# Products of the identity in TensorE's waiting times, in a kernel of attention and MLP layers

### What does this kernel compute?

```python
x = x + tanh(g_xattn[0]) * attention0(layernorm(x), ctx, mask)   # 16 heads, with projections
x = x + tanh(g_ffn[0])   * mlp0(layernorm(x))                    # gelu, on the better half of 128 rows
x = x + tanh(g_xattn[1]) * attention1(layernorm(x), ctx, ctx)    # 8 heads, no projections
x = x + tanh(g_ffn[1])   * mlp1(layernorm(x))                    # silu gate, weights lut[idx]
```

### What does the change do?

TensorE's list gets 223 steps `hold_*`, with 1083 products in all. Each multiplies the 128x128 identity by itself into the first 128 columns of `pa`, `pf` or `pg`, at points where that bank is not in use; nobody reads the result. The last number of a step is how many products it holds. Each step first waits on a semaphore that says the bank's last contents were taken. The order of all other steps is the same on every engine. The branches `scale0`, `scale2` and `scale3` are added to VectorE's steps too, but its list names none of them.

```diff
--- before
+++ after
@@ -124,49 +124,75 @@
...
-        query0.0.0-1 key0.0.0-1 value0.0.0-1 lut.0.0-10 query0.1.0-1 lut.0.11-14 key0.1.0-1 lut.0.15 value0.1.0-1 lut.0.16-17 max0.0.0-1 lut.0.18-19
-        max0.0.2-5 lut.0.20 max0.0.6-7 lut.0.21 max0.0.8-11 lut.0.22 max0.0.12 lut.0.23 max0.0.13-15 turnmax0.0 lut.0.24-29 exp0.0 lut.0.30-31
-        query0.2 exp0.0.1 lut.0.32-36 exp0.0.2 pv0.0 query0.2.1 lut.0.37 exp0.0.3 lut.0.38-40 exp0.0.4 lut.0.41-43 exp0.0.5 lut.0.44 pv0.0.1 exp0.0.6
...
-        pv1.6 turn3.5 exp1.6.3 up3.5.0-1 exp1.6.4-5 up3.5.2-3 exp1.6.6 pv1.6.1 up3.5.4-5 exp1.6.7 max1.7 pv1.6.2 max1.7.1 up3.5.6 max1.7.2 up3.5.7
-        max1.7.3 pv1.6.3 max1.7.4 up3.5.8 max1.7.5 up3.5.9 max1.7.6-7 up3.5.10-11 turnmax1.7 down3.5.0-8 exp1.7 down3.5.9-11 exp1.7.1-4 pv1.7.0-1
-        turn3.6 exp1.7.5-6 up3.6.0-1 exp1.7.7 up3.6.2-3 pv1.7.2-3 up3.6.4-11 down3.6.0-11 turn3.7 up3.7.0-11 down3.7.0-11""",
+        query0.0 hold_spare.0.5 query0.0.1 hold_spare.0.2 key0.0.0-1 hold_spare.0.2 value0.0.0-1 hold_spare.0.4 lut.0.0-10 query0.1.0-1 lut.0.11-14
+        key0.1.0-1 lut.0.15 value0.1.0-1 lut.0.16-17 hold_spare.0.6 max0.0.0-1 lut.0.18-19 max0.0.2 hold_spare.0.3 max0.0.3 hold_spare.0.5 max0.0.4
+        hold_spare.0.5 max0.0.5 lut.0.20 max0.0.6 hold_spare.0.5 max0.0.7 lut.0.21 max0.0.8 hold_spare.0.5 max0.0.9 hold_spare.0.5 max0.0.10
+        hold_spare.0.5 max0.0.11 lut.0.22 max0.0.12 lut.0.23 max0.0.13 hold_spare.0.4 max0.0.14 hold_spare.0.5 max0.0.15 hold_spare.0.8 hold_spare.0.4
+        turnmax0.0 lut.0.24-29 exp0.0 lut.0.30-31 query0.2 exp0.0.1 lut.0.32-36 exp0.0.2 pv0.0 query0.2.1 lut.0.37 exp0.0.3 lut.0.38-40 exp0.0.4
+        lut.0.41-43 exp0.0.5 lut.0.44 pv0.0.1 exp0.0.6 lut.0.45-47 exp0.0.7 pv0.0.2 lut.0.48 exp0.0.8 lut.0.49 pv0.0.3 exp0.0.9 lut.0.50-51 exp0.0.10
...
+        hold_mlp0.1.2 turnmax0.3 hold_mlp0.1.8 hold_mlp0.1.8 hold_mlp0.1.7 values1.1 rank.2 max1.1.7 pick.2 hold_value1.1.8 turnmax1.1 up2.2.0-3
+        exp0.3 hold_shift1.1.8 hold_shift1.1.4 exp0.3.1 up2.2.4-7 hold_shift1.1.1 exp0.3.2 pv0.3 hold_shift1.1.8 hold_shift1.1.2 query0.5.0-1 exp0.3.3
+        down2.2.0-3 hold_query0.5.3 exp0.3.4 pv0.3.1 hold_query0.5.8 hold_query0.5.5 turn3.0 exp0.3.5 down2.2.4-6 hold_query0.5.2 exp0.3.6 down2.2.7
+        up3.0 hold_query0.5.4 exp0.3.7 up3.0.1 spread.2.0-1 hold_query0.5.2 exp0.3.8 pv0.3.2 up3.0.2-3 pv0.3.3 hold_query0.5.4 exp0.3.9
+        hold_query0.5.1 up3.0.4 hold_query0.5.5 exp0.3.10 up3.0.5 pv0.3.4 exp0.3.11 hold_query0.5.5 up3.0.6 hold_query0.5.5 exp0.3.12 pv0.3.5
+        hold_query0.5.2 exp0.3.13 up3.0.7 hold_query0.5.8 exp0.3.14 hold_query0.5.2 pv0.3.6 exp0.3.15 up3.0.8 hold_query0.5.4 pv0.3.7 hold_query0.5.8
...
+        up2.7.4-5 max1.6.4 up2.7.6-7 down3.4.0-2 max1.6.5 down3.4.3-5 max1.6.6 down2.7.0-3 max1.6.7 down2.7.4-7 hold_value1.6.4 turnmax1.6
+        spread.7.0-1 down3.4.6-11 hold_shift1.6.8 hold_shift1.6.7 exp1.6 values1.7 hold_mlp0.7.6 exp1.6.1 hold_mlp0.7.8 exp1.6.2 pv1.6 hold_mlp0.7.8
+        hold_mlp0.7.8 hold_mlp0.7.8 hold_mlp0.7.5 turn3.5 exp1.6.3 up3.5.0-1 exp1.6.4 hold_mlp0.7.8 hold_mlp0.7.2 exp1.6.5 up3.5.2-3 hold_mlp0.7.1
+        exp1.6.6 pv1.6.1 up3.5.4-5 hold_mlp0.7.7 exp1.6.7 max1.7 pv1.6.2 max1.7.1 up3.5.6 max1.7.2 up3.5.7 hold_mlp0.7.1 max1.7.3 pv1.6.3 max1.7.4
+        hold_mlp0.7.2 up3.5.8 hold_mlp0.7.5 max1.7.5 up3.5.9 hold_mlp0.7.2 max1.7.6 hold_mlp0.7.4 max1.7.7 hold_mlp0.7.3 up3.5.10-11 hold_mlp0.7.7
+        turnmax1.7 down3.5.0-8 hold_mlp0.7.8 hold_mlp0.7.7 exp1.7 down3.5.9-11 exp1.7.1-2 hold_mlp0.7.6 exp1.7.3 hold_mlp0.7.4 exp1.7.4 pv1.7.0-1
+        hold_mlp0.7.8 hold_mlp0.7.8 hold_mlp0.7.5 turn3.6 exp1.7.5-6 up3.6.0-1 exp1.7.7 hold_mlp0.7.5 up3.6.2-3 pv1.7.2-3 up3.6.4-5 hold_mlp0.7.6
+        up3.6.6-7 hold_mlp0.7.6 up3.6.8-9 hold_mlp0.7.6 up3.6.10-11 hold_mlp0.7.6 down3.6.0-11 hold_mlp0.7.8 hold_mlp0.7.8 hold_mlp0.7.8 hold_mlp0.7.8
+        hold_mlp0.7.8 hold_mlp0.7.8 hold_mlp0.7.8 hold_mlp0.7.1 turn3.7 up3.7.0-11 hold_shift1.7.2 down3.7.0-11""",
...
@@ -842,6 +868,36 @@
+                elif name == "hold_start":
+                    pe.wait_ge(weights_loaded, 16 * 7)
+                    hold(pa, k)
+                elif name == "hold_spare":
+                    pe.wait_ge(weights_loaded, 16 * 7)
+                    hold(pf, k)
+                elif name == "hold_mlp0":
+                    pe.wait_ge(mlp0_added, p + 1)
+                    hold(pf, k)
+                elif name == "hold_mlp1":
+                    pe.wait_ge(mlp1_added, p + 1)
+                    hold(pg, k)
+                elif name == "hold_query0":
+                    pe.wait_ge(q_taken, p + 1)
+                    hold(pa, k)
+                elif name == "hold_key0":
+                    pe.wait_ge(k_taken, p + 1)
+                    hold(pa, k)
+                elif name == "hold_value0":
+                    pe.wait_ge(values_ready[0], p + 1)
+                    hold(pa, k)
+                elif name == "hold_value1":
+                    pe.wait_ge(values_ready[1], p + 1)
+                    hold(pa, k)
+                elif name == "hold_shift0":
+                    pe.wait_ge(shift_ready[0], p + 1)
+                    hold(pa, k)
+                elif name == "hold_shift1":
+                    pe.wait_ge(shift_ready[1], p + 1)
+                    hold(pa, k)
                 elif name == "down3":
                     if k == 0:
                         pe.wait_ge(silu_ready, OC * (p + 1))
@@ -850,6 +906,11 @@
                               wd[0:OM[o], o, :], start=o == 0, stop=o == OC - 1)
                     if k == NB * OC - 1:
                         last.then_inc(down_ready, 1)
+
+            def hold(bank, n):
+
+                for _ in range(n):
+                    mm(bank[:, 0:128], ident[:, :], ident[:, :])
...
@@ -1078,6 +1139,22 @@
                     if k == 0:
                         dve.wait_ge(attention_added[0], p + 1)
                     stats(1, x1, p, k)
+                elif name == "scale0":
+                    if p > 0:
+                        dve.wait_ge(q_projected, 2 * p)
+                    scale(0, xin[p % 3], xn0, p)
+                elif name == "scale2":
+                    dve.wait_ge(tokens_picked, p + 1)
+                    if p > 0:
+                        dve.wait_ge(q_split[1], 2 * p)
...
```

More of the change, by code:

```diff
@@ L126 @@
     "pe": """
-        query0.0.0-1 key0.0.0-1 value0.0.0-1 lut.0.0-10 query0.1.0-1 lut.0.11-14 key0.1.0-1 lut.0.15 value0.1.0-1 lut.0.16-17 max0.0.0-1 lut.0.18-19
-        max0.0.2-5 lut.0.20 max0.0.6-7 lut.0.21 max0.0.8-11 lut.0.22 max0.0.12 lut.0.23 max0.0.13-15 turnmax0.0 lut.0.24-29 exp0.0 lut.0.30-31
-        query0.2 exp0.0.1 lut.0.32-36 exp0.0.2 pv0.0 query0.2.1 lut.0.37 exp0.0.3 lut.0.38-40 exp0.0.4 lut.0.41-43 exp0.0.5 lut.0.44 pv0.0.1 exp0.0.6
-        lut.0.45-47 exp0.0.7 pv0.0.2 lut.0.48 exp0.0.8 lut.0.49 pv0.0.3 exp0.0.9 lut.0.50-51 exp0.0.10 lut.0.52-53 exp0.0.11 lut.0.54 pv0.0.4
@@ L131 @@
[L131 to L166, removed]
@@ new lines @@
+        lut.0.41-43 exp0.0.5 lut.0.44 pv0.0.1 exp0.0.6 lut.0.45-47 exp0.0.7 pv0.0.2 lut.0.48 exp0.0.8 lut.0.49 pv0.0.3 exp0.0.9 lut.0.50-51 exp0.0.10
+        lut.0.52-53 exp0.0.11 lut.0.54 pv0.0.4 exp0.0.12 lut.0.55 pv0.0.5 exp0.0.13 lut.0.56-57 exp0.0.14 lut.0.58-59 exp0.0.15 pv0.0.6-7 lut.0.60-74
+        key0.2.0-1 lut.0.75-79 value0.2.0-1 lut.0.80-81 turnmax0.1 lut.0.82-88 query0.3 lut.0.89 rank.0 lut.0.90-93 query0.3.1 lut.0.94 pick.0
+        lut.0.95 exp0.1 up2.0.0-3 hold_query0.3.2 exp0.1.1 lut.0.96-98 exp0.1.2 up2.0.4-5 lut.0.99 up2.0.6-7 exp0.1.3 pv0.1 down2.0 lut.0.100
@@ new lines @@
+        hold_query0.3.2 exp0.1.4 down2.0.1 lut.0.101 pv0.1.1 exp0.1.5 down2.0.2-4 lut.0.102 exp0.1.6 down2.0.5-6 lut.0.103 down2.0.7 lut.0.104
+        exp0.1.7 spread.0.0-1 pv0.1.2-3 exp0.1.8 lut.0.105-106 exp0.1.9 lut.0.107-108 exp0.1.10 lut.0.109-110 exp0.1.11 lut.0.111 pv0.1.4 exp0.1.12
+        lut.0.112 pv0.1.5 exp0.1.13 lut.0.113-114 exp0.1.14 lut.0.115-116 exp0.1.15 pv0.1.6 hold_query0.3.1 pv0.1.7 hold_query0.3.5 max1.0
+        lut.0.117-118 max1.0.1 lut.0.119-120 max1.0.2 lut.0.121-123 max1.0.3 lut.0.124-125 max1.0.4 lut.0.126-127 max1.0.5 lut.0.128 key0.3.0-1
@@ new lines @@
+        max1.0.6 lut.0.129-131 max1.0.7 value0.3.0-1 lut.0.132-136 turnmax0.2 lut.0.137-139 rank.1 lut.0.140 values1.0 lut.0.141-143 pick.1 turnmax1.0
+        exp0.2 up2.1.0-2 exp0.2.1 up2.1.3 exp0.2.2 up2.1.4-6 exp0.2.3 up2.1.7 pv0.2 hold_shift1.0.1 exp0.2.4 query0.4.0-1 down2.1 exp0.2.5 pv0.2.1
+        down2.1.1-2 exp0.2.6 down2.1.3 hold_query0.4.8 hold_query0.4.5 down2.1.4-5 hold_query0.4.2 exp0.2.7 down2.1.6-7 hold_query0.4.7 exp0.2.8
+        spread.1.0-1 pv0.2.2-3 hold_query0.4.2 exp0.2.9 hold_query0.4.8 hold_query0.4.2 exp0.2.10 hold_query0.4.8 hold_query0.4.3 exp0.2.11 pv0.2.4
@@ new lines @@
+        hold_query0.4.4 exp0.2.12 pv0.2.5 hold_query0.4.4 exp0.2.13 hold_query0.4.8 exp0.2.14 hold_query0.4.8 hold_query0.4.3 exp0.2.15 pv0.2.6
```

(49 more changed lines are left out.)

### Where does the old version spend its time?

How to read it: one execution, slowest core, us unless ns; L and a number is a source line. 1 busy time by engine, 2 the same in 40 slices (tenths; PEclk the granted TensorE clock), 3 DMA queues, 4 the chain that set the end, 5 groups by cost and what they waited for, 6 DMA issues and landing times.

```text
span 777.1 us, 12486 instructions
## 1 busy us (share of the span) xinstructions
PE 639.4 (82%) x4840; PEld 384.4 (49%) x4840; DVE 478.5 (62%) x906; ACT 297.7 (38%) x404; POOL 195.5 (25%) x192
## 2 busy tenths in 40 slices
PE   4879989989778669697977898789899969798757
PEld 2435436534433355355545654456556647455445
DVE  6786758768664657466865667469665466353222
ACT  1104613440445325442553355336566542233201
POOL 5700015212350235002530424023400341401010
PEclk9959999999985769978898989899999998798979
DMA  7876554345244560635354543362434233221100
GB/s 190 263 216 152 111 160 147 105 140 167 72 153 149 172 207 16 176 115 145 105 180 170 159 151 99 126 208 71 154 129 148 88 113 135 71 81 45 43 27 14
DMA packets 63019, 100.48 MB, mean 129 GB/s; under 512 B 10464, under 2 KB 20704, under 8 KB 62960
## 3 DMA queue, kind: packets, MB, share of 16 engines
q1 hardware_dynamic: 62960, 99.68, 42.5%
HBM read 56.02 MB, written 42.86 MB: 127 GB/s over the span
## 4 chain that ended last, share of the span: by engine, by line
PE 51%; DVE 14%; DMA 10%; POOL 9%; issue 7%; ACT 5%; SPq 3%; POOLq 0%; DVEq 0%; ACTq 0%
PE pg L619 20%; PE pf L619 9%; PE pv L619 8%; PE mxp L619 7%; DVE mx L1039 6%; PE exq L619 4%; ACT P L907 3%; DMA mden<-in_mrow 3%; POOL xnf L1178 2%; PE pa L619 2%; DMA outputs<-OG 2%; DMA QT<-orows 2%; POOL xn L1178 1%; POOL rstd L1193 1%; DMA k_rows<-ngs 1%
## 5 line engine op out<-in xcount | busy, mean ns | idle before, releaser
L1039 DVE TENSOR_REDUCE mx<-mxp 128x4 f32<-128x1024 f32 x180 | 220.2, 1223 | 118.2 <-PE mxp L619 117.5
L907 ACT ACTIVATE P<-exq 128x1024 f32<-128x1024 f32 x188 | 192.4, 1023 | 154.3 <-PE exq L619 144.9
L619 PE MATMUL mxp<-KT,QT 26*128 26x256 f32 (+1 forms) x720 | 97.8, 352 | 49.7 <-issue 25.5
L619 PEld LDWEIGHTS mxp<-KT,QT 26*128 26x128 f32 (+1 forms) x720 | 60.6, 205 | 109.3 <-issue 51.7
L619 PE MATMUL pv<-P,V 128*16 128x256 f32 (+1 forms) x1536 | 108.8, 408 | 1.0 <-ACT P L907 0.5
L619 PE MATMUL exq<-QT,KT 28*128 28x256 f32 (+1 forms) x752 | 101.7, 349 | 9.2 <-ACT P L907 8.5
L619 PEld LDWEIGHTS exq<-QT,KT 28*128 28x128 f32 (+1 forms) x752 | 61.9, 201 | 34.3 <-ACT P L907 18.8
L619 PE MATMUL pg<-V,arena 128*128 128x512 bf16 (+1 forms) x288 | 71.7, 383 | 3.7 <-DVE arena L994 1.8
L1193 POOL TENSOR_TENSOR rstd<-rstd,mhalf 128x2 f32<-128x2 f32 x32 | 24.7, 772 | 170.8 <-DVE rstd L961 170.4
L1154 DVE SCALAR_TENSOR_TENSOR arena<-arena,pg 128x256 f32<-128x256 f32 (+1 forms) x45 | 18.8, 418 | 73.1 <-ACT arena L941 72.7
L619 PE MATMUL pg<-arena,wg 128*128 128x256 f32 (+1 forms) x180 | 56.3, 440 | 8.2 <-DVE arena L1158 7.0
(11 more groups left out here) (115 smaller groups left out, 797.1 us busy)
## 6 DMA issues: line engine op xcount, KB each, us to landing
QT<-q_rows SPq DMA_DIRECT2D x16, 1024.0 KB, 6.2
KT<-k_rows SPq DMA_DIRECT2D x16, 1024.0 KB, 5.8
q_rows<-qhl SPq DMA_DIRECT2D x48, 256.0 KB, 3.7
k_rows<-khl SPq DMA_DIRECT2D x48, 256.0 KB
outputs<-OG SPq DMA_DIRECT2D x48, 256.0 KB, 4.7
ctx<-in_ctx SPq DMA_DIRECT2D x16, 256.0 KB, 3.4
Oc<-outputs SPq DMA_DIRECT2D x16, 256.0 KB, 3.5
Dc<-recips SPq DMA_DIRECT2D x16, 256.0 KB, 4.1
```

What stands on the lines that cost most here:

```text
L619: return nc.tensor.matmul(o, l, r, start=start, stop=stop, skip_group_check=True)
L907: nc.scalar.activation(P[:, u % PR:u % PR + w, :].rearrange("p u t -> p (u t)"), exp_banks(i, p, k)[:, 512 * (u % 2):512 * (u % 2) + 512 * ...
L1039: nc.vector.tensor_reduce(mx[i][:, b, :, c:c + 5:4].rearrange("p s u -> p u s"), max_banks(i, p, k)[:, :].rearrange("p (u s t) -> p u s t" ...
```

### What were the times without the change?

| what | before |
|---|---|
| median of 3 runs | 782.95 us (782.32 to 787.7) |
| profiled execution, its time / its span | 778.86 / 777.1 us |
| TensorE matmul busy | 639.4 us, 82%, 4840 instructions |
| VectorE busy | 478.5 us, 62% |
| ScalarE busy | 297.7 us, 38% |
| GpSimd busy | 195.5 us, 25% |
| chain that ended last | PE 51%, DVE 14%, DMA 10%, POOL 9%, issue 7%, ACT 5% |
| mean granted clock of TensorE | 0.899 |

### What happened to the run time?

New time over old: 1.122, so slower.

The changed kernel takes 880.74 us (877.01 to 886.32), against 782.63 us for the kernel before in the same comparison: a ratio of 1.122, 95% interval 1.116 to 1.128. The forecast was 768 us, faster. A median here is over all executions of a kernel; a ratio and its interval leave out those executions that fell into a slower state.

The account below looks back on a forecast made before the run. It took TensorE as the bound, 82% busy and 51% of the chain of waits. A 20 us clock gain less 5 us for overlong groups left 15 us gained: 768 us, between 750 and 784.

Parts of the forecast that it names:

- a product of the identity with 128 columns is by estimate 0.11 us: Price of one added product on TensorE, from last-MLP products of 256 columns at 0.22 us; 0.23 us at half speed.
- 1083 x 0.11 = 119 us against 138 us idle, so they should mostly fit: Over the whole kernel, all added products were to take 119 us, mostly within TensorE's 138 us of idle time.
- If they hold the clock: Condition at the last MLP's 6.38 us token wait: 57 products filling 6.2 us keep TensorE from dropping to 1.2 GHz.
- the eight products behind it save about 1.8 us: In the last MLP, products after the 6.38 us token wait would run faster, saving about 1.8 us.
- Half of it is credited, 20 us: Gain from the higher clock on PE's half of the chain: 40 us at most over 157 slow us, 20 credited.
- 5 us for groups that outlast their wait: Deduction of 5 us from the gain, for groups of added products that run longer than the TensorE wait they fill.
- The strongest way to the other side: Clock falls at some stages, groups cost about 240 us against 138 idle, a fifth of excess lands: 803 us; slower 0.13.

### Why was the prediction wrong?

**The main cause of the measured outcome** is the time that the added products take on TensorE. There are 1083 of them, each is two instructions of 0.1125 us at full clock, together 244 us, and the engine had 138 us of idle time over the whole run. Waits cannot hold that much; the rest pushed back everything behind it in TensorE's list, and the kernel took 880.7 us in place of 782.6. With the same steps and half the products the kernel took 775.5 us and was 1.2% faster than before; with the waits of the steps alone, and no product, it took 791.5 us; with all 1083 products and all instructions, but each cut to 16 by 64 columns, 785.8 us. So neither the waits nor the number of instructions made the loss; the length of the products did.

TensorE's time in one profiled execution of each kernel can be split as follows (us, but for the clock). Products: their instructions by the time of one from start to start. Rest: busy less products, the real work. Landed: products less the idle time that went away.

| kernel | span | clock | products | idle | rest | landed |
|---|---|---|---|---|---|---|
| before | 777.1 | 0.899 | 0 | 137.7 | 639.4 | |
| waits alone | 787.8 | 0.890 | 0 | 142.9 | 644.9 | |
| a quarter | 778.6 | 0.939 | 46.4 | 100.2 | 632.0 | 8.9 |
| half | 772.8 | 0.977 | 111.8 | 55.3 | 605.7 | 29.4 |
| all, small | 783.9 | 0.976 | 123.0 | 56.9 | 604.0 | 42.2 |
| after | 880.1 | 0.990 | 243.7 | 42.4 | 594.0 | 148.4 |

For the changed kernel: 148.4 us of products landed on the span, the real work became 45.4 shorter while the clock was higher, and 148.4 - 45.4 = 103.0 is 880.1 - 777.1. That this comes out is bookkeeping and proves nothing; what it gives is the sizes. Executions of the kernel before ranged over 14 us, so differences of a few us between rows mean little; and 18 matmul records are missing from the traces of the last two rows, at most 4 us of busy time.

**The step that failed: "a product of the identity with 128 columns is by estimate 0.11 us".** The price of the added products came from a row of the last MLP before, marked x4, of 0.87 us from start to start, read as four products of 256 columns. They were two: such an f32 product is two instructions, and the row's x4 counts instructions. So 0.11 us is right for an instruction (0.1125 measured) and half of a product. "1083 x 0.11 = 119 us against 138 us idle, so they should mostly fit" was 244 us, and the outcome turned from faster to slower on this term: with half the products, 112 us and so near the 119 that the forecast reckoned with, the kernel took 775.5 us, within the forecast's 750 to 784. The code could have told ahead of the run: it issues two products where the row says x4. The row of the turns, `pg<-ident,xnf`, says x4 too, but its code has four transposes: one instruction each. So the count differs by kind of call.

The trace of the kernel before also has bf16 products of 512 columns, three from 155.01 to 155.67 us (timeline of TensorE); the clock of the 20 us around them was 1.00:

```profile
155.01 0.82 PE L619 MATMUL pg<-V,arena 128*128 128x512 bf16 x3
155.67 0.81 PE L619 MATMUL pg<-x,arena 128*128 128x512 bf16 x3
```

That is 0.22 us for one, 0.055 us for each 128 columns, about a quarter of the 0.225 us of an f32 product of 128 columns. The Trainium skill's page "FP8 and Floating Point Precision", section "TensorE Precision Notes", says that true FP32 takes four passes through the array; the trace agrees with it in this ratio of times.

**"If they hold the clock": they did.** The clock went from 0.899 to 0.990. With half the products it was 0.977, with a quarter 0.939, and with the waits alone 0.890.

**"The eight products behind it save about 1.8 us": right in place.** With half the products the last MLP took 12.12 us from its first gate product to the start of its last products, against 13.91 before, 1.79 us less, and its turn began 0.10 us after the tokens were complete, against 0.06 before, so the products ahead of it cost nothing there. With all of them it began 6.4 us late. (Those "eight products" too were instructions, four products; the sum was taken from times and holds.)

**"Half of it is credited, 20 us" less "5 us for groups that outlast their wait", 15 us gained: too much, and the split is not shown.** With half the products, in total about what the forecast had in mind, the gain was 9 us in the medians and 4.3 us in the profiled executions. By the table the real work became 34 us shorter there, more than the 20 credited, and 29 us of products landed, more than the 5 deducted. These two can't be taken apart: work that got shorter where another engine sets the pace only leaves TensorE more idle, and the table books that as landed too. What is plain is that a total that fits the total idle time need not fit each wait. The idle time before was in many pieces, such as 31 waits for the maxima of 14.9 us together, none over 1.5. Which groups outlast their wait was not tried.

**"The strongest way to the other side"** to a slower kernel named groups that cost twice as much, about 240 us against 138 us, because the clock falls all the same. The size, against 244 us, was right by luck, since the clock did not fall. And it let only a fifth of the excess reach the time, 803 us; in fact the span grew by 103 us, nearly the whole excess of 106.

### What carries over to other kernels?

Filling TensorE's waits with products that nobody reads held its clock here, and at half the amount it paid 1.2% (interval 0.8 to 1.5%). But each filler must end before the wait that it fills does: in a single in-order list it delays everything behind it. Price a filler from start to start in a row of its own type and shape, and count in the code how many instructions one product becomes; a row's count is of instructions. Leave a margin: 112 us of fillers against 138 us of idle time gained only 9 us, and 123 us of small ones, which held the clock as well, gained nothing.

### What did the runs show of the hardware?

- An f32 product of 128 by 128 with 128 columns was two instructions of 0.1125 us each at 2.4 GHz; with 16 columns of weights and 64 moving columns 0.0568 us each, at half the moving columns half the time. A transpose of an f32 tile by the identity was one instruction: the four that the code asks for in each of the eight pairs, to turn the normalised tokens, are 32 in the trace.
- Products with an eighth of the weights and half the columns held the clock at 0.976, where 497 full ones (111.8 us against 123.0 us) held it at 0.977.
- With the clock at 0.990 in place of 0.899, TensorE's real work took 594 us in place of 639 (up to 4 us of the difference may be missing records). VectorE's maxima took 1225 ns for each tile (1223 before) and ScalarE's exponentials 1023 (1023 before), so these neither gained from the clock nor were slowed by the added products.
